# Graph, attention and expert layers in one kernel: edge units move from the steps into the gap between the phases

**Profiler page.** How to read it: one execution, slowest core, us unless ns; L and a number is a source line. 1 busy time by engine, 2 the same in 40 slices (tenths; PEclk the granted TensorE clock), 3 DMA queues, 4 the chain that set the end, 5 groups by cost and what they waited for, 6 DMA issues and landing times.

```text
span 1774.0 us, 41012 instructions
## 1 busy us (share of the span) xinstructions
PE 1517.1 (86%) x11587; PEld 1236.8 (70%) x11587; DVE 1208.2 (68%) x3618; ACT 963.9 (54%) x2263; POOL 718.1 (40%) x805
## 2 busy tenths in 40 slices
PE   0487999979699998879998878998897669999998
PEld 0265788866588885668887556887775557777777
DVE  6888677758777757867775886776555675555555
ACT  6664566655456655545555644565558444444444
POOL 5364566616267643626763444665330230000000
PEclk9999999999999999989999998999998759999999
DMA  5221233302033321103332111478622210000000
GB/s 120 75 68 38 68 87 82 99 21 69 13 89 94 88 75 33 59 25 88 91 88 56 44 47 49 79 75 73 69 73 59 71 39 1 15 14 0 14 15 16
DMA packets 66827, 101.14 MB, mean 57 GB/s; under 512 B 28284, under 2 KB 47762, under 8 KB 66706
## 3 DMA queue, kind: packets, MB, share of 16 engines
q0 software_dynamic: 23424, 63.99, 16.9%
q1 hardware_dynamic: 43282, 35.69, 7.6%
HBM read 93.24 MB, written 6.40 MB: 56 GB/s over the span
## 4 chain that ended last, share of the span: by engine, by line
PE 62%; DVE 14%; ACT 8%; issue 8%; POOL 3%; DMA 2%; DVEq 1%; ACTq 0%; SPq 0%; POOLq 0%
PE TM L562 24%; PE FFP L562 22%; PE TM L638 5%; POOL KV L448 2%; PE FFP L792 2%; PE PT L713 2%; PE PT L554 2%; ACT PT L963 1%; ACT FT L961 1%; ACT HID L1036 1%; DMA IDXR<-in_edges 1%; DVE HID L1425 1%; DVE ST L1523 1%; DVE X L1518 1%; DVE H L1259 1%
## 5 line engine op out<-in xcount | busy, mean ns | idle before, releaser
L448 POOL DMA_INDIRECT KV<-xn_hl,IDXR x488 | 471.3, 966 | 276.6 <-issue 131.3
L562 PE MATMUL FFP<-FT,WBs 128*128 (+2 forms) x1920 | 287.3, 302 | 9.1 <-DVE FT L1652 6.2
L562 PE MATMUL TM<-WBs,HID 128*125 128x256 f16 x2400 | 278.4, 274 | 11.9 <-DVE X L1518 11.8
L562 PEld LDWEIGHTS TM<-WBs,HID 128*125 128x125 f16 x2400 | 265.2, 137 | 16.5 <-issue 13.7
L562 PEld LDWEIGHTS FFP<-FT,WBs 128*128 128x128 f16 x1920 | 188.4, 99 | 86.2 <-DVE FT L1652 7.8
L1082 ACT ACTIVATE HID<-FFP,PRM 128x375 f16<-128x375 f32 x320 | 168.2, 526 | 126.9 <-PE FFP L562 126.8
L961 ACT ACTIVATE FT<-PT,PRM 128x250 f32 (+3 forms) x216 | 119.9, 555 | 161.4 <-PE PT L554 161.4
L1538 DVE TENSOR_TENSOR HID<-FFP,HID 128x375 f16<-128x375 f32 x320 | 144.8, 479 | 40.0 <-ACT FFP L1084 39.2
L1212 ACT ACTIVATE HID<-FFP,EB 128x375 f16<-128x375 f32 (+1 forms) x160 | 83.7, 523 | 149.2 <-PE FFP L562 149.0
L1084 ACT ACTIVATE FFP<-FFP,PRM 128x375 f32<-128x375 f32 x320 | 159.4, 498 | 0.0
L562 PE MATMUL TM<-WAs,FT 128*125 128x512 f16 x600 | 143.8, 381 | 17.2 <-DVE QS L1469 17.2
(11 more groups left out here) (228 smaller groups left out, 2588.5 us busy)
## 6 DMA issues: line engine op xcount, KB each, us to landing
STB<-in_wb SPq DMA_DIRECT2D x20, 410.0 KB, 3.4
KV<-xn_hl,IDXR POOLq DMA_INDIRECT x488
STA<-in_wa SPq DMA_DIRECT2D x25, 205.0 KB, 2.9
WBs<-in_mw SPq DMA_DIRECT2D x5, 819.5 KB, 4.3
X<-in_x SPq DMA_DIRECT2D x5, 560.0 KB
xn_hl<-KV SPq DMA_DIRECT2D x5, 560.0 KB
QS<-in_x SPq DMA_DIRECT2D x5, 560.0 KB
out<-X SPq DMA_DIRECT2D x5, 560.0 KB
```

The lines of the kernel that those rows point to most:

```text
L448: pool.indirect_dma_start(out=GAT[:, r, c, :], out_offset=None, in_=a["xn_hl"], in_offset=bass.IndirectOffsetOnAxis(ap=IDXR[:, r, 2 * c:2 ...
L562: last = pe.matmul(out, lhs(x, k), rhs(y, k), start=(k == 0 and s == 0), stop=(not more and k == chunks - 1 and s == len(PASSES) - 1))
```

**Starting point.**

- time, median of 3 runs: 1778.33 us (1777.35 to 1779.84)
- the profiled execution: 1775.78 us, its span 1774.0 us
- TensorE busy: 1517.1 us (86%)
- VectorE busy: 1208.2 us (68%)
- ScalarE busy: 963.9 us (54%)
- GpSimd busy: 718.1 us (40%)
- chain that ended last: PE 62%, DVE 14%, ACT 8%, issue 8%, POOL 3%, DMA 2%

**Reference program.**

```python
# x (3125, 256); src, dst (50000,), sorted by dst; D = 256, 8 heads of 32, 4 layers
xn = layernorm(x)
# branch 1: a graph layer over 50,000 edges
agg = segment_sum(xn[src], dst, 3125)
z = (1 + eps) * xn + agg
t = relu(batchnorm(z @ W1 + b1))
gnn = relu(batchnorm(t @ W2 + b2 + xn))
# branch 2: four transformer layers with linear attention
y = xn
for i in range(4):
    h = ln(y, ln1[i])
    q = softmax(h @ Wq[i] * s, over a head's 32); k = softmax(h @ Wk[i] * s, over the 3125 tokens)
    context = einsum("nd,ne->de", k, h @ Wv[i])          # per head
    y = y + (q @ context) @ Wo[i] + bo[i]
    y = y + gelu(ln(y, ln2[i]) @ W1[i] + b1[i]) @ W2[i] + b2[i]    # 256 -> 1024 -> 256
x = x + gnn + y
# eight experts, the two best of each token
out = x + moe(layernorm(x))
```

**Patch.** The ring of units in a step shrinks from 6 to 5 slots. Each layer has 5 further units (`t_...`) with slots of their own: their indices are loaded behind the fourth group of the layer before (at the start: with those of the first step, before the last store of xn), their one-hots are made in the last step of the layer before, between the third and the fourth output tile, their gathers stand before each group of phase A, and TensorE sums four of them between the attention output of group 0 and the transposes, and one behind the transposes. The gathers of slots 3 and 4 of a layer's first step go behind the scale of its second norm. Phase A changes in two places: VectorE takes the fifth query and value tile before the sums of the first three, and in groups 1 to 4 ScalarE copies the first value tile's high half before the factor. Sizes and offsets of buffers, and one wait before the graph layer, are left out of the diff here.

```diff
@@ -45,8 +45,13 @@
 EG = EC * P
 UNITS = EDGES // EG + NT
 NA = 8
-RING = 6
-EXTRA = UNITS - L * NG * RING
+RING = 5
+TU = 5
+SLOTS = RING + TU
+LU = TU + NG * RING
+EXTRA = UNITS - L * LU
+T_IDS = L * NG * RING + EXTRA
+AHEAD = 3
 assert 0 < EXTRA <= 2
 GF = 2 * D
 GC = GF // P
...
@@ -219,6 +225,17 @@
         x_loaded = [sem(f"x_loaded{u}") for u in range(2)]
         idx_loaded = [sem(f"idx_loaded{u}") for u in range(RING)]
         gathered = [sem(f"gathered{u}") for u in range(RING)]
+        t_idx_loaded, t_gathered = sem("t_idx_loaded"), sem("t_gathered")
+
+
+        def one_hots(slot, c):
+            return OHS[:, slot, c, :] if slot < SLOTS - 2 else OHX[:, slot - (SLOTS - 2), c, :]
+
+        def done(layers, n, u=0):
+            return layers * TU + n * RING + u
+
+        def t_done(l, t=0):
+            return l * LU + t
 
         block = ctx.enter_context(nc.Block())
...
@@ -284,21 +301,29 @@
             for g in range(NG - 1):
                 store_xn(g)
                 load_wa0(g + 1)
-            store_xn(NG - 1)
 
             sp.wait_ge(S["list_ready"], 3)
 
-            def edges_of(n, units=range(RING)):
-
-                for r in units:
+            def edges_of(layers, n):
+
+                for r in range(RING):
                     start = sp.value_load(LROW[0:1, ds(n * RING + r, 1)], min_val=0, max_val=EDGES)
 
-                    sp.wait_ge(S["agg_mm"], n * RING + r + 1)
-                    sp.wait_ge(S["oh_loc"], n * RING + r + 1)
+                    sp.wait_ge(S["agg_mm"], done(layers, n, r + 1))
+                    sp.wait_ge(S["oh_loc"], done(layers, n, r + 1))
                     sp.dma_start(IDXR[:, r, :], a["edges"][ds(start, EG), :].rearrange("(p c) w -> p (c w)", c=EC))\
                         .then_inc(idx_loaded[r], 16)
 
-            edges_of(0, range(EXTRA))
+            def t_edges_of(l):
+
+                for t in range(TU):
+                    start = sp.value_load(LROW[0:1, ds(l * TU + (T_IDS + t), 1)], min_val=0, max_val=EDGES)
+                    sp.dma_start(IDXR[:, RING + t, :], a["edges"][ds(start, EG), :].rearrange("(p c) w -> p (c w)", c=EC))\
+                        .then_inc(t_idx_loaded, 16)
+
+            edges_of(0, 0)
+            t_edges_of(0)
+            store_xn(NG - 1)
             with sp.Fori(0, L) as l:
 
                 def load_wb(l, g):
@@ -311,7 +336,6 @@
                 sp.dma_start(PRM[:, :], a["prm"][ds(l, 1)].rearrange("a p c -> p (a c)"))\
                     .then_inc(S["prm_loaded"], 16)
                 sp.dma_start(BO, a["bias"][ds(l * 2, 1), 0:D].broadcast_to([P, D])).then_inc(S["bo_loaded"], 16)
-                edges_of(l * NG, range(EXTRA, RING))
                 with sp.Fori(1, NG) as g:
                     load_wb(l, g)
 
@@ -321,10 +345,11 @@
                         .then_inc(S["wa_loaded"], 16)
                 with sp.Fori(0, NG - 1) as g:
                     next_wa(l, g)
-                    edges_of(l * NG + g + 1)
+                    edges_of(l + 1, l * NG + g + 1)
+                t_edges_of(l + 1)
                 next_wa(l, NG - 1)
 
-                edges_of(l * NG + NG, range(EXTRA))
+                edges_of(l + 1, l * NG + NG)
 
             sp.wait_ge(S["f2_evac"], L * NG * TG + 1)
             sp.dma_start(GW1, a["gw1"]).then_inc(S["gw_loaded"], 16)
...
@@ -438,20 +463,28 @@
             rstd(U1, NG - 1)
             split_a(NG - 1, NG - 1)
 
-            def gathers(n, slots):
+            def gather(r, landed):
+                for c in range(EC):
+                    pool.indirect_dma_start(
+                        out=GAT[:, r, c, :], out_offset=None, in_=a["xn_hl"],
+                        in_offset=bass.IndirectOffsetOnAxis(ap=IDXR[:, r, 2 * c:2 * c + 1].bitcast(U32), axis=0))\
+                        .then_inc(landed, 16)
+
+            def gathers(layers, n, slots):
 
                 for r in slots:
                     pool.wait_ge(idx_loaded[r], 16 * n + 16)
 
-                    hold(pool, S["agg_mm"], n * RING + r + 1)
-                    for c in range(EC):
-                        pool.indirect_dma_start(
-                            out=GAT[:, r, c, :], out_offset=None, in_=a["xn_hl"],
-                            in_offset=bass.IndirectOffsetOnAxis(ap=IDXR[:, r, 2 * c:2 * c + 1].bitcast(U32), axis=0))\
-                            .then_inc(gathered[r], 16)
+                    hold(pool, S["agg_mm"], done(layers, n, r + 1))
+                    gather(r, gathered[r])
+
+            def t_gathers(l, t):
+
+                hold(pool, t_idx_loaded, 16 * TU * (l + 1))
+                gather(RING + t, t_gathered)
 
             hold(pool, S["xn_stored"], 32 * NG)
-            gathers(0, range(EXTRA))
+            gathers(0, 0, range(AHEAD))
             with pool.Fori(0, L) as l:
 
                 def phase_a(g):
@@ -467,21 +500,22 @@
                                            RINV[:, j, :].unsqueeze(2).to_broadcast([TT, HEADS, DH]), ALU.mult)\
                             .then_inc(S["q_norm"], 1)
 
+                t_gathers(l, 0)
                 phase_a(0)
                 hold(pool, S["bo_loaded"], 16 * l + 16)
                 pool.tensor_scalar(BO, BO, W_UP / HEADS, 0.0, ALU.mult, ALU.add).then_inc(S["bo_up"], 1)
                 for g in range(1, NG):
-                    if EXTRA + g - 1 < RING:
-                        gathers(l * NG, (EXTRA + g - 1,))
+                    t_gathers(l, g)
                     phase_a(g)
                 rstd(U2, l * NG)
+                gathers(l, l * NG, range(AHEAD, RING))
                 with pool.Fori(0, NG - 1) as g:
                     n = l * NG + g
-                    gathers(n + 1, range(0, 4))
+                    gathers(l + 1, n + 1, range(0, 4))
                     rstd(U2, n + 1)
-                    gathers(n + 1, range(4, RING))
+                    gathers(l + 1, n + 1, range(4, RING))
                     rstd(U1, n + NG)
-                gathers(l * NG + NG, range(EXTRA))
+                gathers(l + 1, l * NG + NG, range(AHEAD))
                 rstd(U1, l * NG + 2 * NG - 1)
 
             def bn_scales(i, chunks, g0, b0):
...
                         pe.wait_ge(*second)
                     if j > 1:
                         pe.wait_ge(S["ao_evac"], n * TG + j)
                     mm3(TM[:TT, j % 2, :D], lambda x, k: ft(x, k, g * GT + j * TT, TT),
                         lambda y, k: M[:, y, k, :], KC).then_inc(S["ao_mm"], 1)
 
-            def aggregate(n, u, free):
-
-                pe.wait_ge(S["oh_done"], n * RING + u + 1)
+            def sum_rows(slot, bank):
+                for c in range(EC):
+                    for s in range(2):
+                        last = pe.matmul(TM[:TT, bank, :D], one_hots(slot, c), GAT[:, slot, c, s * D:(s + 1) * D],
+                                         start=(c == 0 and s == 0), stop=(c == EC - 1 and s == 1))
+                last.then_inc(S["agg_mm"], 1)
+
+            def aggregate(layers, n, u, free):
+
+                pe.wait_ge(S["oh_done"], done(layers, n, u + 1))
                 pe.wait_ge(*free)
                 pe.wait_ge(gathered[u], 16 * EC * n + 16 * EC)
-                for c in range(EC):
-                    for s in range(2):
-                        last = pe.matmul(TM[:TT, u % 2, :D], OH[:, u, c, :], GAT[:, u, c, s * D:(s + 1) * D],
-                                         start=(c == 0 and s == 0), stop=(c == EC - 1 and s == 1))
-                last.then_inc(S["agg_mm"], 1)
+                sum_rows(u, u % 2)
+
+            def t_aggregate(l, t):
+
+                pe.wait_ge(S["oh_done"], t_done(l, t + 1))
+                if t < 2:
+                    pe.wait_ge(S["ao_evac"], l * NG * TG + (5, 6)[t])
+                else:
+                    pe.wait_ge(S["agg_add"], t_done(l, t))
+                if t == 0:
+                    pe.wait_ge(t_gathered, 16 * EC * TU * (l + 1))
+                sum_rows(RING + t, (t + 1) % 2)
 
             def ff1(l, g, n, free):
 
...
@@ -757,8 +805,11 @@
                 pe.wait_ge(S["wb_split"], 3 * (l * NG + NG))
                 n0 = l * NG
                 attention_out(l, 0, n0, (S["qv_evac"], (n0 + NG) * TG + 1), (S["qv_evac"], (n0 + NG) * TG + 1))
+                for t in range(TU - 1):
+                    t_aggregate(l, t)
                 turn(U2, n0, H2, {0: (U1.lo, 3 * (n0 + NG) + 1), 2: (U2.hi, 12 * n0 + 4)})
-                step(l, 0, n0, (S["ao_evac"], (n0 + 1) * TG + 1), False, True)
+                t_aggregate(l, TU - 1)
+                step(l, 0, n0, (S["agg_add"], t_done(l, TU + 1)), False, True)
                 with pe.Fori(1, NG - 1) as g:
                     n = l * NG + g
                     step(l, g, n, (S["f2_evac"], n * TG + 1), True, True)
...
@@ -1017,18 +1069,22 @@
 
                 hold(act, S["f2_evac"], l * NG * TG + 1)
                 split_hi(STB, S["wb_loaded"], WBs, WBS, S["wb_split"], n, g)
+                def v_hi(j):
```

(136 more changed lines are left out.)

**Outcome.** The edit hardly moved the run time (-0.49%).

| | before | after |
|---|---|---|
| time, median of 11 runs each | 1779.05 us (1774.04 to 1787.78) | 1767.16 us (1760.96 to 1778.58) |
| the profiled execution, its span | 1775.78, 1774.0 us | 1765.09, 1762.8 us |
| TensorE, VectorE busy | 1517.1, 1208.2 us | 1514.3, 1216.6 us |
| ScalarE, GpSimd busy | 963.9, 718.1 us | 960.7, 722.9 us |

The ratio of the times is 0.9951 [0.9929, 0.9972], 8.7 us less; the medians lie 11.9 us apart. The time after is inside the range that was forecast.

A forecast was written before the change was run, and what follows sets the result against it. The prediction took TensorE to pace the feed-forward steps, and ScalarE once the sixth unit is gone. Gains of 13, 6 and 2 us against costs of 4 and 5 gave -21 + 9 = -12 us: 1766 us, range 1757 to 1778.

The forecast's parts named there:

- The steps: Feed-forward steps: without the sixth unit ScalarE gives the pace, and each of 20 steps gains 0.65 us, 13 us in all.
- The gap: Between the phases before the transposes: four units fit TensorE's idle 4.39 us; faster first ff1 matmuls save 1.5 us a layer, 6 in all.
- The fifth query tile: Phase A: taken ahead of the sums, it releases the last context product some 0.5 us earlier a layer, 2 us.
- The value tile's high half: Phase A: copying it before the factor is worth nothing, since VectorE then waits for the second tile.
- The layer's end: Before the last step's fourth output tile: five one-hots push the layer's end by about 1 us, costing 4 in all.
- The start: Kernel start: ten index loads ahead of the last store make it and the one-hots about 5 us later, once.
- The strongest way to slower: ScalarE swallows the step's gain and TensorE stays slow, leaving costs of 9 us less 2: about 1785 us; slower 0.10.

**Why the kernel is faster, and why the prediction was right in its total and wrong in its steps.**

The main cause: TensorE paces the feed-forward steps, and the change takes one unit of 0.87 us out of each of 20 of them. Taking that unit out of the kernel before, and doing it nowhere, made it 27 us faster (1754.81 against 1780.63 us, ratio 0.9849 [0.9824, 0.9874]). That is near the 17.4 us of 20 times 0.87 and the 10.6 us of a stall in the last layer, which went too; the match is rough, since the profiled execution of that run had a mean granted clock of 0.946 against 0.959 before, and showed a gain of 11.4 us only. The two edits in phase A, alone, gave 7.8 us (ratio 0.9956 [0.9934, 0.9978]). The change measured 8.7 us, and 8.4 us in a second set of runs: what it does with the five units elsewhere takes some 26 of these 35 us back, a figure that rests on adding separate runs. By the same sum the move of the units, gains and costs together, is worth about 1 us, and the 8.7 us are little more than what the two edits in phase A give alone; each of the two figures has an interval of some 4 us to either side.

The forecast was 1766 us from a sum of -21 and +9 us, and 1767.16 was measured. That the total held is luck: errors cancel, some 20 us on each side. Not counted in were 4 us in the steps, a stall of 10.6 us, 3 us in phase A and 3.3 us behind the layers, where the instructions are the same, the granted clock is 0.91 in both traces, and the cause is open. Too low on the other side were the gap by 6 us, the layer's end by about 8 and the start by 7:

- **The steps** (forecast 13 us, at 0.65 us each, since ScalarE would take the pace over). This term was too small. The two last chunks of a step now take 3.21 us back to back at 1.60 us each, and ff1 is shorter by 0.87 us in the mean of the steps behind the first, the stalled one left out; ScalarE had 0.74 us of idle time per chunk, and it does not pace. The steps gained about 17 us.
- **The stall** (not forecast at all). The last 17 of the 122 units are padding and read row 0 with all 512 descriptors. In the kernel before they ran in the last layer's steps, where 10.6 us were lost. With the padding's reads spread over the rows the kernel before was 7.3 us faster and the stall gone. The changed kernel with the padding put back into the steps has the slow gathers there and no stall, so there five units a step left time for them. It is not the net gain: the padding now slows the gathers in phase A, and with spread padding in both kernels the change is still worth 9.7 us (1767.07 against 1776.73).
- **The gap** (forecast 6 us from a clock that no longer falls there). The gain came and was given back. ff1's first 24 matmuls take 3.38 us instead of 4.99, about 1.65 us a layer. The attention output ahead of them ran at half clock for most or part of its time in three layers of four (6.36, 5.25 and 5.24 us; 3.64 at full clock), where it did so in two before. Nor do the four units quite fit: with a wait of 1.23 us for VectorE's addition to Z they fill 5.0 us between the attention output and the transposes (482.25 to 487.23 us) where TensorE stood idle for 4.39, and without the attention output itself the gap is 0.2 to 1.0 us longer. GpSimd's gathers stand in front of the first step's statistics, where VectorE now waits 3.20 us for GpSimd instead of 1.94 in the second layer; that costs 0.5 to 0.6 us in three layers. Together -6.6, +5.1 and +1.9 us: nothing. The clock is also not tied to the units: with the sixth unit out and nothing in the gap, the attention output took 6.19 us in the first layer, too.
- **The fifth query tile** (forecast 2 us, 0.5 a layer). The mechanism held, at 0.39 us a layer, and the clock came on top: the way to the attention output, 27.76 us in the third layer before, took 25.25 us in every layer with phase A's edits alone. The value tile's high half, forecast to be worth nothing, is in the same run and was not tried by itself; the third key product came 0.36 us closer behind the second, 1.1 us over the three later layers.
- **The layer's end** (forecast 4 us for five one-hots). The one-hots cost 0.5 us a layer. The rest was in no term: the first output tile of the last step takes 4.38 us instead of 2.79, at a mean granted clock of 0.61, and 1.4 to 1.7 us a layer go there. The same tile took 4.45 us, also at 0.61, with the sixth unit left out and no one-hots, so that part is a price of the unit's absence and is already in the 27 us. At the next layer's start VectorE stands 1.72 us where it only waited for its own operand before: 1.6 us more in each of three layers. With spread padding this loss was 0.6 to 0.9 us, so the slow gathers lengthen it.
- **The start** (forecast 5 us, through the late store). It cost 11.9 us. The store went 6.4 us later (83.82 against 77.45 us), which is near the forecast; the one-hots and gathers were in no term. Seven one-hots of 0.92 us stand ahead of the layers instead of two, and the first comes 2.7 us later (85.11 against 82.38 us) since it waits for the indices: together 7.1 us to the first layer's memset. Then 16 gathers instead of 8, begun late behind the store, stand in front of GpSimd's half of the weights (4.7 us). With the store put ahead of the index loads those 4.7 us were gone, but the memset came 8.1 us later and the third key product 3.0 us later, in a single run.

The strongest way to slower was that ScalarE swallows the step's gain. Nothing of it was seen: in the chain of the step no wait for ScalarE stands between the last two chunks.

What VectorE waits for at the layer's start is argued, not shown by a run that removes it. A packet of an instruction queue starts at 394.6 us in the changed kernel, 1.7 us behind the first memset of the layer, and the wait ends at 396.45 us. In the kernel before that packet starts 0.7 us behind the memset (382.0 against 381.28 us), and VectorE's reductions cover it. The Trainium skill, page "Runtime: NRT & Kernel Launch", section "Instruction fetch mechanics", says that a taken branch whose target is outside the window held forces a DMA fetch before execution goes on; the wait of 1.72 us at the head of the layers' loop fits that, and no run here shows that it is one.

Open: why the clock falls on the attention output in some layers and not in others. Open, too, is why the changed kernel ran at 1757.0 us with the padding put back into the steps, and at 1767.07 us with spread padding on the same chip: the profiled spans are alike (1761.2 and 1760.1 us), and the faster runs had a mean granted clock of 0.963 to 0.966. With the padding in the steps it stands 26 us ahead of the kernel before (ratio 0.9853 [0.9834, 0.9872]), with the units moved to the same places. So the price of those places is not fixed by the move; which units stand there, and the clock, may both have a part in it.

**What to carry to other kernels.**

Where one engine paces a loop, work taken out of the loop is worth its full time there, and it is the places that receive it which must be priced: every queue in front of the first use (loads, one-hots, gathers), not the engine that looked idle. Idle time that a clock drop follows can be filled and the drop still happen one product earlier, so a clock gain is entered only after the whole stretch between two fixed products has been compared. And look at what padding reads: a list's unused tail can be its most expensive part.

**What the runs showed of the hardware that was not expected.**

- Gathers whose descriptors all read one row keep the DMA engines busy longer for the same bytes: 24.2% against 9.5% of the engines in the same stretch, with 768 packets and 2.10 MB both times. In 30 us of the last layer's steps they kept the 16 engines 76 to 92% busy, with 1.9 to 2.1 MB moved.
- Runs of one kernel differ by 1% with TensorE's granted clock: the changed kernel's 11 runs go from 1760.96 us at a mean granted clock of 0.967 to 1778.58 us at 0.950. In the rows, the same 30 matmuls take 3.64 us at full clock and 6.36 us mostly at half of it. The Trainium skill, page "TensorE: Matmul & The Clock Gate", "Part 1: The HAM clock gate", says that the clock gate knows two states and that a cold start varies from run to run; the trace agrees on the states, with 0.50 and 1.00 over these two stretches. From run to run the rows vary too: the second layer's attention output took 3.64 us in one profiled execution of the changed kernel and 6.27 us in another.
- With 0.87 us of TensorE's work taken out of a step, another product of it was slower by 1.6 us (2.79 to 4.45 us), at a granted clock of 0.61 there instead of 1.00.
